# Scales broadcast by TensorE into the scores' banks, masks in the middle of the recurrence over chunks, a unit's values stored in one piece

**Trace summary.** The page is one execution under the profiler, slowest core; times in us unless marked ns, Lnnn a source line. Parts: engine busy times, 40 slices in busy tenths (PEclk is TensorE's granted clock), DMA queues, the critical chain, the costliest instruction groups (busy, mean ns, idle before and its releaser), DMA issues. The chain is left out here.

```text
span 2329.6 us, 78341 instructions
## 1 busy us (share of the span) xinstructions
PE 1875.7 (81%) x31266; PEld 1078.5 (46%) x31266; DVE 2050.5 (88%) x5467; ACT 1083.9 (47%) x1700; POOL 84.5 (4%) x28
## 2 busy tenths in 40 slices
PE   6777468987888898888888889887888898367886
PEld 3333134444444444444444444444444444246775
DVE  6887599999999999999989989998999998487774
ACT  4665235454444454445544444544545455034553
POOL 0000000000000000000000000000000000153300
PEclk9898779999999999999999999999999999578997
DMA  4555634655555565545655554665455543433400
GB/s 139 178 214 184 178 92 112 147 134 131 124 127 125 119 150 130 125 106 134 145 123 126 138 124 109 145 143 125 110 126 129 117 113 87 159 154 136 145 27 27
DMA packets 224663, 300.25 MB, mean 129 GB/s; under 512 B 96784, under 2 KB 114192, under 8 KB 218128
## 3 DMA queue, kind: packets, MB, share of 16 engines
q1 hardware_dynamic: 174416, 212.11, 35.9%
q10 hardware_dynamic: 48704, 78.68, 13.3%
q0 software_dynamic: 1152, 4.19, 0.5%
HBM read 240.85 MB, written 50.86 MB: 125 GB/s over the span
## 5 line engine op out<-in xcount | busy, mean ns | idle before, releaser
L670 PE MATMUL m_ps_a<-m_valT,m_w_bc 128*128 128x512 f32 x2048 | 962.1, 619 | 59.8 <-DMA m_valT<-scratch_valT 32.0
L670 PEld LDWEIGHTS m_ps_a<-m_valT,m_w_bc 128*128 128x128 f32 x2048 | 389.8, 198 | 491.1 <-issue 483.7
L958 DVE TENSOR_TENSOR m_prod<-m_psi,m_shear 128x128 f32<-128x128 f32 x960 | 369.0, 384 | 0.0
L962 DVE TENSOR_TENSOR m_psi<-m_psi,m_prod 128x128 f32<-128x128 f32 x960 | 368.4, 384 | 0.0
L818 ACT ACTIVATE m_sq<-m_ps_a 128x512 f32<-128x512 f32 x256 | 152.8, 597 | 372.4 <-PE m_ps_a L670 367.9
L833 ACT ACTIVATE m_kT<-m_ps_g 128x512 f32<-128x512 f32 x128 | 72.0, 596 | 249.8 <-PE m_ps_g L716 249.8
L716 PE MATMUL m_ps_g<-m_ident,m_k 128*128 128x128 f32 x512 | 88.9, 330 | 103.8 <-DVE m_k L1060 103.5
L695 PE MATMUL m_ps_g<-m_q,m_k 32*64 32x64 f32 x8192 | 122.8, 232 | 45.3 <-issue 38.9
L695 PEld LDWEIGHTS m_ps_g<-m_q,m_k 32*64 32x64 f32 x8192 | 107.5, 133 | 100.2 <-ACT m_dX L840 53.3
L819 ACT ACTIVATE m_raw<-m_ps_a 128x512 f32<-128x512 f32 x256 | 151.6, 592 | 0.0
L755 PEld LDWEIGHTS m_ps_y<-m_q,m_X 32*16 32x16 f32 x7168 | 105.2, 94 | 84.1 <-issue 84.1
(11 more groups left out here) (143 smaller groups left out, 3061.7 us busy)
## 6 DMA issues: line engine op xcount, KB each, us to landing
m_scale<-scratch_norm SPq DMA_DIRECT2D x256, 256.0 KB, 5.3
m_w_bc<-in_w_bcT ACTq DMA_DIRECT2D x252, 256.0 KB, 4.7
m_shear<-scratch_n_alpha SPq DMA_DIRECT2D x64, 256.0 KB, 5.3
m_shear<-scratch_beta SPq DMA_DIRECT2D x256, 64.0 KB, 4.1
m_det<-scratch_gd SPq DMA_DIRECT2D x256, 64.0 KB, 4.5
scratch_gateT<-gate SPq DMA_DIRECT2D x8, 1024.0 KB, 3.9
scratch_valT<-val SPq DMA_DIRECT2D x8, 1024.0 KB, 4.5
scratch_svgT<-svg SPq DMA_DIRECT2D x8, 1024.0 KB, 5.5
```

The source lines that it names most:

```text
L670: mm = pe.matmul(ps_a[j % 2].ap(), w_bc[:, j, kt, :], valT[:, kt, :], start=(kt == 0), stop=(kt == KI - 1), skip_group_check=True)
L958: dve.tensor_tensor(prod.ap(), psi_t[half][:, :, :, :, t], shear_t[half][:, :, :, t].unsqueeze(1).to_broadcast([P, 2, 2, HALF * NC]), ALU. ...
L962: ins = dve.tensor_tensor(psi_t[half][:, :, :, :, t + 1], psi_t[half][:, :, :, :, t], prod[:, :, ::-1, :], ALU.add)
```

**Old kernel.**

- time, median of 3 (lowest to highest): 2337.86 us (2332.62 to 2339.93)
- profiled execution: its own time, its span: 2331.21 us, 2329.6 us
- VectorE (DVE) busy: 2050.5 us, 88%
- TensorE (PE) busy: 1875.7 us, 81%
- ScalarE (ACT) busy: 1083.9 us, 47%
- DMA moved: 300.25 MB, of it 256 issues of 256 KB for the spread scales

**Reference program.**

```python
bc = einsum('bti,oi->bto', value, W_bc).reshape(B, T, H, 4, N)
bc = bc / (sqrt(sum(bc * bc, axis=-1, keepdims=True)) + EPS)      # one norm per step, head and j
Bz, Bx, Cz, Cx = (bc[..., j, :] for j in range(4))
def step(z, s):                                                    # over the 512 steps
    S = 1.0 / (1.0 + dt * k + dt * dt * A)
    z = S * (z - dt * A * s + dt * (Bz * u))
    s = s + dt * z + dt * (Bx * u)
    y = einsum('bhn,bhnd->bhd', Cz, z) + einsum('bhn,bhnd->bhd', Cx, s)
x = x + layernorm(((y + skip * value) * silu(gate)) @ W_out.T)
x = x + layernorm(ffn(layernorm(x)))                               # x itself is normalised before the first block
```

**Modification.** The scales no longer come spread to 128 partitions. Four DMAs bring the 16 rows of 512 into `scale_rows` (rows 0 to 3 of each block of 32 partitions, the others zero), and TensorE multiplies each block by the matching rows of `to_heads`, the transpose of the matrix that sums over heads, into the four banks of `ps_g` (`broadcast_scales`). It does so for the next unit in the midst of the products, after the masks of the unit at hand have read the scores from these banks. VectorE reads the scales from `ps_g`. The masks move from behind the recurrence over chunks to behind its step c = 4. The values u are laid out by group, so that a unit's load is one piece of 1 KB per partition. `to_heads` is made once by TensorE and ScalarE.

```diff
--- before.py
+++ after.py
@@ -106,7 +106,7 @@
         val = sb("val", [P, KI, T])
         gate = sb("gate", [P, KI, T])
         svg = sb("svg", [P, KI, T])
-        u = sb("p_u", [P, TT, DI])
+        u = sb("p_u", [P, HG, TT, HP * DH])
         logits = sb("logits", [2 * H, T])
         compact = sb("p_compact", [P, 2, P])
         ez, ek, lz, w, dt, kd, zero, e_inv, n_alpha, beta = (
@@ -292,7 +292,7 @@
                     act.wait_ge(u_stored.sem, u_stored.at(b, -1))
                     for t in range(TT):
                         act.wait_ge(u_made.sem, u_made.at(b, t))
-                        act.activation(u[:, t, :], ps_u[t % 2].ap(), ACT.Copy).then_inc(u_ready.sem, u_ready.step)
+                        act.activation(u[:, :, t, :], ps_u[t % 2].ap().rearrange("p (g c) -> p g c", g=HG), ACT.Copy).then_inc(u_ready.sem, u_ready.step)
 
                 deviation(0)
                 copy_xnT(0)
@@ -448,7 +448,8 @@
         u = sb("u", [P, 2, TT, HP * DH])
         raw = [sb(f"raw{s}", [P, NJ, T]) for s in range(2)]
         sq = sb("sq", [P, NJ, T])
-        scale = sb("scale", [P, NJ, T])
+        scale_rows = sb("scale_rows", [P, T])
+        to_heads = sb("to_heads", [P, P])
         rows_ = sb("rows", [P, T])
         compact = sb("compact", [P, SEG])
         factor = sb("factor", [P, SEG])
@@ -500,7 +501,8 @@
         rows_ready = sig("rows_ready", HG)
         compact_in = sig("compact_in", HG * NJ, 16)
         rows_stored = sig("rows_stored", HG, 16)
-        scale_in = sig("scale_in", HG * HP, 16)
+        scale_in = sig("scale_in", HG * NJ, 16)
+        scales_made = sig("scales_made", HG)
         scaled = sig("scaled", HG)
         raw_used = sig("raw_used", HG)
         k_ready = sig("k_ready", HG)
@@ -512,6 +514,7 @@
         dX_made = sig("dX_made", HG)
         dX_ready = sig("dX_ready", HG)
         passed, sp_passed = sem("passed"), sem("sp_passed")
+        turned = sem("turned")
         even_outputs = sig("even_outputs", HG)
         coef_ready = sig("coef_ready", HG)
         X_ready = sig("X_ready", HG * (NC - 1))
@@ -550,8 +553,7 @@
                     return dram[name][b].rearrange("(g h) t -> h g t", h=HP)[h, groups]
 
                 def load_u(b, group):
-                    heads_of_group = slice(group * HP * DH, (group + 1) * HP * DH)
-                    sp.dma_start(u[:, group % 2], dram["u"][b][:, :, heads_of_group]
+                    sp.dma_start(u[:, group % 2], dram["u"][b][:, group]
                                  ).then_inc(u_in[group % 2].sem, u_in[group % 2].step)
 
                 def load_val(b, kt):
@@ -598,10 +600,10 @@
                                  compact.ap()).then_inc(rows_stored.sem, rows_stored.step)
                     sp.wait_ge(rows_stored.sem, rows_stored.at(b, group))
                     sp.sem_inc(sp_passed, 1)
-                    sp.wait_ge(scaled.sem, scaled.at(b, group - 1))
-                    for h in range(HP):
-                        src = dram["norm"][u_].rearrange("(j h) t -> h j t", h=HP)[h]
-                        sp.dma_start(scale[h * N:(h + 1) * N, :, :], spread(src)).then_inc(scale_in.sem, scale_in.step)
+                    sp.wait_ge(scales_made.sem, scales_made.at(b, group - 1))
+                    for j in range(NJ):
+                        sp.dma_start(scale_rows[j * N:j * N + HP, :],
+                                     dram["norm"][u_, j * HP:(j + 1) * HP, :]).then_inc(scale_in.sem, scale_in.step)
 
                 load_n_alpha(0, 0)
                 for group in range(HALF):
@@ -610,7 +612,7 @@
                     sp.dma_start(w_bc[:, j, :, :].rearrange("p k m -> p (k m)"), a["w_bcT"][0, j]).then_inc(w_in[j].sem, w_in[j].step)
                 for kt in range(KI):
                     load_val(0, kt)
-                sp.wait_ge(const_set, 5)
+                sp.wait_ge(const_set, 6)
                 load_factor(0, 0)
                 load_gd(0, 0)
                 load_gd(0, 1)
@@ -654,10 +656,10 @@
 
             @block.tensor
             def _(pe):
-                for s in (a_made, *val_used, sums_made, g_made, kT_made, dX_made, y_made, even_outputs):
+                for s in (a_made, *val_used, sums_made, scales_made, g_made, kT_made, dX_made, y_made, even_outputs):
                     pe.sem_inc(s.sem, s.given * s.step)
                 pe.wait_ge(consts_in, 80)
-                pe.wait_ge(const_set, 5)
+                pe.wait_ge(const_set, 6)
 
                 def product(b, group, j, parts):
 
@@ -683,6 +685,15 @@
                                        start=True, stop=True, skip_group_check=True)
                     mm.then_inc(sums_made.sem, sums_made.step)
 
+                def broadcast_scales(b, group):
+
+                    pe.wait_ge(scale_in.sem, scale_in.at(b, (group + 1) * NJ - 1))
+                    for j in range(NJ):
+                        rows = slice(j * N, (j + 1) * N)
+                        mm = pe.matmul(ps_g[:, j, :], to_heads[rows, :], scale_rows[rows, :],
+                                       start=True, stop=True, skip_group_check=True)
+                    mm.then_inc(scales_made.sem, scales_made.step)
+
                 def rows_of(c):
                     return slice(c % 2 * C, (c % 2 + 1) * C)
 
@@ -717,7 +728,7 @@
                                               k[:, part, pair * P:(pair + 1) * P], ident.ap())
                         mm.then_inc(kT_made.sem, kT_made.step)
 
-                def inner(b, group, ahead):
+                def inner(b, group, ahead, following=True):
 
                     s = group % 2
                     if ahead:
@@ -735,7 +746,13 @@
                         scores(s, c)
                     if ahead:
                         product(b, group + 2, 1, range(KI))
-                        product(b, group + 2, 2, range(KI))
+                        product(b, group + 2, 2, (0, 1))
+                    if following:
+                        pe.wait_ge(g_ready.sem, g_ready.at(b, group * 2 + 1))
+                        pe.sem_inc(passed, 1)
+                        broadcast_scales(b, group + 1)
+                    if ahead:
+                        product(b, group + 2, 2, (2, 3))
 
                 def inner_outputs(s, odd):
                     for c in range(odd, NC, 2):
@@ -775,10 +792,16 @@
                     pe.sem_inc(passed, 1)
                     inner_outputs(s, 1).then_inc(y_made.sem, y_made.step)
 
+                for j in range(NJ):
+                    mm = pe.matmul(ps_s[j * N:(j + 1) * N, 0:P], head_sum.ap(), ident.ap(),
+                                   start=True, stop=True, skip_group_check=True)
+                mm.then_inc(turned, 1)
+                pe.wait_ge(turned, 2)
                 for group in range(2):
                     for j in range(NJ):
                         product(0, group, j, range(KI))
                     sum_squares(0, group)
+                broadcast_scales(0, 0)
                 transpose_k(0, 0)
                 inner(0, 0, True)
 
@@ -787,7 +810,7 @@
                         outputs(b, group, not (last and group >= LAST - 1))
                         if not (last and group == LAST):
                             transpose_k(b, group + 1)
-                            inner(b, group + 1, not (last and group >= LAST - 2))
+                            inner(b, group + 1, not (last and group >= LAST - 2), not (last and group >= LAST - 1))
                 over_rows(pe, body)
 
             @block.scalar
@@ -796,8 +819,10 @@
                           y_ready, y_stored):
                     act.sem_inc(s.sem, s.given * s.step)
                 act.wait_ge(consts_in, 80)
-                act.wait_ge(const_set, 5)
+                act.wait_ge(const_set, 6)
                 own_a = sem("own_act")
+                act.wait_ge(turned, 1)
+                act.activation(to_heads.ap(), ps_s[:, 0:P], ACT.Copy).then_inc(turned, 1)
                 act.activation(A.ap(), A.ap(), ACT.Exp).then_inc(own_a, 1)
                 act.wait_ge(own_a, 1)
                 act.activation(nA.ap(), A.ap(), ACT.Copy, scale=-1.0).then_inc(own_a, 1)
@@ -920,12 +945,13 @@
                           coef_ready, X_ready):
                     dve.sem_inc(s.sem, s.given * s.step)
                 dve.memset(one.ap(), 1.0).then_inc(const_set, 1)
+                dve.memset(scale_rows.ap(), 0.0).then_inc(const_set, 1)
                 dve.memset(e_end.ap(), 1.0).then_inc(const_set, 1)
                 dve.memset(factor.ap(), 1.0).then_inc(const_set, 1)
                 dve.memset(ps_y.ap(), 0.0).then_inc(const_set, 1)
                 dve.memset(carry.ap(), 1.0).then_inc(const_set, 1)
                 own = Own(own_dve)
-                dve.wait_ge(const_set, 5)
+                dve.wait_ge(const_set, 6)
                 dve.memset(carry[:, :, 0:1], 0.0).then_inc(own.sem, own.one())
                 for row in range(2):
                     for comp in range(2):
@@ -1031,13 +1057,13 @@
```

(25 more changed lines are left out.)

**Outcome.** New time over old: 1.0080, so slower.

The changed kernel takes 2356.70 us, median of 7 runs (2349.93 to 2362.65); the kernel before 2337.86 us (2324.28 to 2341.19, also 7 runs). The ratio is 1.0080, 95% interval 1.0057 to 1.0104: slower by 0.8%, about 19 us, where 2330 us was forecast. The profiled execution took 2356.69 us, its span is 2355.0 us.

The account below looks back on a forecast made before the run. VectorE was taken to bound the long middle stage. From 2338 us, 8 went for the spread-scales wait, 3 were added for units without a wait for k, and some 3 went for shorter issue waits: 2330 us, range 2314 to 2350.

Parts of the forecast that it names:

- in the long middle stage: Frame of the forecast: the repeated unit of four heads, 27.0 us, where VectorE is busy 383.09 of 400 us.
- VectorE's own work keeps its amount: VectorE's work: two multiplications by scales only take one operand from PSUM, and the masks are only moved.
- The broadcast's cost: TensorE's added broadcast of the scales: 1.1 us a unit, 70 us of TensorE over 64 units.
- The rival that they would not: Four broadcasts do not overlap: 3.5 us a unit, 1.4 us over the wait, near 2425 us; slower given 0.22.
- TensorE's slack: TensorE's wait for k, 98.0 us in 47 places, takes nearly all the broadcast; 3 us lost in units without one.
- The waits that went: VectorE's wait for the spread scales, 8.4 us, goes; issue waits there, 29.5 us, stay or shorten by some 3 us.
- The margin: In the unit shown, broadcast reached at 1032.8, scales needed by VectorE near 1035.6: about 1.7 us to spare.

**Why the prediction was wrong.**

The forecast was 2330 us, 8 us faster: VectorE would lose its wait for the spread scales, and TensorE would hide the broadcast in its own wait for VectorE's k. Measured were 2356.7 us, 19 us slower. Two costs of order, neither counted, are the main cause; the first was mended alone, the second on top of it:

- **The first broadcast stood in the wrong place of TensorE's order.** VectorE waited 14.6 us at its first multiply by the scales. With only that broadcast moved ahead of the second unit's third product the kernel took 2344.5 us, 1.0038 of the kernel before instead of 1.0080: about 10 us, or 12 to 14 by the medians. The step of the prediction that failed is its frame, "in the long middle stage": it summed over the repeated unit and never followed the first one. Some 4 us of the stall came back, since the wait for the next unit's roots (5.1 us once the stall was gone) vanished behind it. In the kernel before, a stall of 13.6 us put at the same place cost only 5 us (0.5 to 10).
- **The masks took two fillers out of a dependent chain.** The prediction's step "VectorE's own work keeps its amount" put their move at nothing. The instructions kept their length, but two of the psi steps that had filled gaps behind dependent instructions were spent beside the independent masks, and an undisturbed unit (one without other waits, from one multiply by the scales to the next) went from 25.60 to 25.85 us. With no psi steps spent beside the masks, in the kernel that already had the first broadcast early, the undisturbed units took 25.6 us again and the kernel 2333.8 us, 10.7 us less (15 by the ratios). With only the masks moved in the kernel before, its undisturbed units took 25.89 us and it was 0.2% slower, 5 us. So the quarter of a microsecond a unit is shown; how much of the 11 to 15 us is its own is not, since the same edit also ended the masks sooner for TensorE.

By the ratios the loss adds up: 0.42% for the first, 0.65% for the second, less the 0.27% that the change gains with both mended (0.9973 of the kernel before, 0.9952 to 0.9995), is 0.80%. That 0.27%, about 6 us, is near the forecast 8 partly by luck, because the terms were too small on both sides:

- **The broadcast's cost** was right: 1.15 us a unit measured, 1.1 forecast; the four matmuls overlap. The rival that they would not (2425 us) did not happen.
- **TensorE's slack** was misjudged. From 340 to 1990 us, inside the middle stage, its wait for k fell from 98.2 to 21.3 us, as it also waited 42.2 us for the masks ahead of the broadcast. VectorE's wait for the chunk states, which TensorE computes, rose by 18 us (20.3 to 38.4), and that for the roots by 9 us (0.8 to 9.4); 3 us in all had been put down for TensorE. Yet it is not the amount of work that does it: with every broadcast issued twice the wait for the chunk states was 29.8 us and the kernel 2339.1 us, against 37.5 and 2344.5 us with one. In the trace the longest of these waits stand behind stalls of TensorE's issue of up to 4.7 us. That the wait for k had caught such stalls before is read from the traces and tested by no run.
- **The waits that went** were underrated in turn. From 300 us to the end of the middle stage the wait for the spread scales was 14.9 us (8.4 had been read, from a window that ended at 1900 us), and what the profile puts down to issue or to ScalarE's copy at the same multiply fell from 34.6 to 13.2 us, where 3 us had been given. All waits of VectorE from 340 to 1990 us together fell only from 72 to 67 us. With the spread issued as well, into a tile that nothing reads, the kernel took 2398.6 us against 2344.5 us.
- **The margin** of 1.7 us between the broadcast and VectorE's use of it held: behind the first unit the multiply waited 3.7 us, in two places.

**What to carry to other kernels.**

Follow the first turn of a pipeline by hand, apart from its steady state: an operation moved to an engine that runs in program order also waits for all that stands ahead of it, and the fill has an order of its own. Where independent instructions serve as fillers in a dependent chain, they are a budget: an independent piece of work moved into the chain is itself a filler and should not be given one. Before a wait is counted as slack, see what it may catch; here the stalls of TensorE's issue reached VectorE once TensorE's wait for k was used up.

**What the hardware showed that was not expected.**

- More work on TensorE made the kernel faster: with eight more broadcast instructions a unit the issue waits ahead of the inner outputs fell from 48.0 to 20.6 us and the time by 5 us. In the changed kernel these waits recur at the same places in each batch row. The longest stand in the outputs of a row's last unit (762.22 us, and 978.24 us one row later), in the middle of a run of 32 small matmuls between which the program waits for nothing:

```profile
762.22 1.01 PE L760 MATMUL m_ps_y<-m_g,m_u 64*16 64x64 f32 x26 [4.41 <-issue]
...
784.07 3.70 PE L672 MATMUL m_ps_a<-m_valT,m_w_bc 128*128 128x512 f32 x8 [2.33 <-issue]
...
978.24 1.01 PE L760 MATMUL m_ps_y<-m_g,m_u 64*16 64x64 f32 x26 [4.15 <-issue]
```

  The Trainium skill, Runtime: NRT & Kernel Launch, section Instruction fetch mechanics, says that a taken branch outside the fetched window stalls until the target is loaded. The wait of 2.33 us at 784.07, the first product behind TensorE's loop turn, has the place for that; the longer ones do not, as they stand about 20 us ahead of the turn. What they are stays open: no run here tests it.
- A stall of TensorE can cost more than its length. During the 4.41 us above the granted clock fell to 0.50, the level of 1.2 GHz, and stayed there for 6.8 us. The eight transposes behind the stall took 1.97 us, where those of the next unit took 1.09, and then VectorE waited 2.41 us for the chunk states:

```profile
759.60:766.40 6.80, 4.18 (x36) 3.18 (x36) 6.80 (x15) 1.68 (x3) 0.00 (x0) 0.50 0.16 31
770.38 0.23 DVE L1129 TENSOR_TENSOR m_cross<-m_coef,m_dX 128x64 f32<-128x64 f32 x1 [2.41 <-ACT m_dX L865]
```

- 1 MB of DMA a unit whose data no engine reads cost 46 to 54 us of 2344.
